# A transformer block with routed experts: PSUM shared out as three banks for the scores and three for the exponents, halves in place of whole steps, gate and up in one product, the router spread over more slots

## The diff under test

1. *Three banks per kind.* Bank 0 and bank 3 always hold the first head of a step, of the scores and of the exponents; the second head's bank alternates, 1 and 2, 4 and 5 (`bank_of`). Each maximum and each exponential is now two instructions of 512 columns, one for each head, and each counts by itself. PE waits until the first half of the step before is through, for the scores as for the exponents.
2. *x in front of the maximum.* `take_x1` stands at slot 10, t = 2 in front of the reductions.
3. *The router.* Its first 16 operations stand at every second spot from slot 6 to slot 13, the last two at slot 15; ACT's exponential for it goes from slot 10 to slot 14. `LATE` takes four slots more, so it is 32 tiles long, and `POOL_PLACE` of the last batch moves from tile 30 to tile 34.
4. *Merged gate and up.* The two weights stand in one tensor, and one matmul of 2 x 176 columns takes the place of two.

```diff
 XT_BANK, GU_BANK, HT_BANK, Y_BANK = 0, 1, 3, 4
-EXP_AREA = 2
+SCORE_BANK, EXP_BANK = 0, 3
...
-        + [(NB + 1, k) for k in range(6, 12)] + [None, None, (NB + 2, 2)])
+        + [(NB + 1, k) for k in range(6, NH)] + [None, None, (NB + 2, 2)])
...
+def bank_of(first, side, step):
+    return first + 1 + step % 2 if side else first
...
-                    wait(pe, maxes_done, lambda n: 2 * GROUP * (NG * n + g + 1), n, d)
+                    wait(pe, maxes_done, lambda n: 4 * GROUP * (NG * n + g + 1), n, d)
...
-                            wait(pe, maxes_done, lambda b: STEPS * b + step + AHEAD_STEPS - 1, b, d)
+                            wait(pe, maxes_done, lambda b: 2 * (STEPS * b + step + AHEAD_STEPS) - 1, b, d)
...
-                                mm = pe.matmul(ps[:, 2 * half + side, :], q_st[bs % 2][rows, js, P * t:P * (t + 1)],
+                                mm = pe.matmul(ps[:, bank_of(SCORE_BANK, side, step), :], q_st[bs % 2][rows, js, P * t:P * (t + 1)],
...
-                            wait(pe, exps_done, lambda b: STEPS * b + step, b, d)
+                            wait(pe, exps_done, lambda b: 2 * (STEPS * b + step) - 1, b, d)
...
-                                mm = pe.matmul(ps[:, 2 * EXP_AREA + side, :], k_st[b % 2][rows, j, P * t:P * (t + 1)],
+                                mm = pe.matmul(ps[:, bank_of(EXP_BANK, side, step), :], k_st[b % 2][rows, j, P * t:P * (t + 1)],
...
-                for i, w in enumerate((wg_t, wu_t)):
-                    mm = pe.matmul(ps[:, GU_BANK + m % 2, INTER * i:INTER * (i + 1)], x_t[m % 2],
-                                   w[:, :, :].rearrange("p c h -> p (c h)")[:, bass.ds(e * INTER, INTER)],
-                                   start=True, stop=True)
-                mm.then_inc(gu_ready, 1)
+                pe.matmul(ps[:, GU_BANK + m % 2, 0:2 * INTER].rearrange("p (a h) -> p a h", a=2), x_t[m % 2],
+                          wgu_t[:, :, :, :].rearrange("p a c h -> p a (c h)")[:, :, bass.ds(e * INTER, INTER)],
+                          start=True, stop=True).then_inc(gu_ready, 1)
...
-                            act.activation(probs[:, g % 2, pair_at:pair_at + 2, S * t:S * (t + 1)],
-                                           ps[:, 2 * EXP_AREA:2 * EXP_AREA + 2, :], ACT.Exp, scale=SCALE).then_inc(exps_done, 1)
+                            for side in range(2):
+                                act.activation(probs[:, g % 2, pair_at + side, S * t:S * (t + 1)],
+                                               ps[:, bank_of(EXP_BANK, side, step), :], ACT.Exp, scale=SCALE).then_inc(exps_done, 1)
...
-                    if k == 10 and 0 <= b - 2 < NB:
+                    if k == 14 and 0 <= b - 2 < NB:
...
-            ROUTER_AT = ([BATCH_TILES + 27 + i for i in range(16)] + [BATCH_TILES + 46, BATCH_TILES + 47]
+            ROUTER_AT = ([BATCH_TILES + 27 + 2 * i for i in range(16)] + [BATCH_TILES + 61, BATCH_TILES + 62]
...
+                        x1 = misc_at(b, k, 0) if t == 2 else None
+                        if x1 and x1[0] == "x1":
+                            take_x1(x1[1], d)
...
-                            dve.tensor_reduce(maxes[g % 2][:, :, hh // 2, tile:tile + 1], ps[:, 2 * area:2 * area + 2, :],
-                                              AX.X, ALU.max).then_inc(maxes_done, 1)
+                            for side in range(2):
+                                dve.tensor_reduce(maxes[g % 2][:, side, hh // 2, tile:tile + 1],
+                                                  ps[:, bank_of(SCORE_BANK, side, step), :], AX.X, ALU.max).then_inc(maxes_done, 1)
...
-                        if other and other[0] == "x1":
-                            take_x1(other[1], d)
-                        elif other and other[0] == "o":
+                        if other and other[0] == "o":
```

More of the change, by code:

```diff
@@ L203, in adaln_block @@
         row_s = sb("row_s", [NB, ROW_N])
-        wg_t = sb("wg_t", [P, NC, P])
-        wu_t = sb("wu_t", [P, NC, P])
+        wgu_t = sb("wgu_t", [P, 2, NC, P])
         wd_t = sb("wd_t", [HALF, 2 * NE, D])
@@ L829, in weigh_values @@
                     if hh == 0:
-                        wait(pe, exps_done, lambda b: 2 * GROUP * (NG * b + g), b, d)
+                        wait(pe, exps_done, lambda b: 4 * GROUP * (NG * b + g), b, d)
                         wait(pe, pv_taken, lambda b: NG * b + g - 1, b, d)
@@ L869, in _ @@
             pe.wait_ge(map_step, MAP_STEPS)
-            pe.wait_ge(exps_done, STEPS * NB)
+            pe.wait_ge(exps_done, 2 * STEPS * NB)
             def turn_rows(m, q, d):
@@ L976, in ffn_weights @@
                     act.wait_ge(setup_filled, SETUP_FFN + i + 1)
-                    act.copy((wg_t, wu_t, wd_t)[w][:, c0:c0 + n, :].rearrange("p k d -> p (k d)"),
+                    act.copy((wd_t if w == 2 else wgu_t[:, w, :, :])[:, c0:c0 + n, :].rearrange("p k d -> p (k d)"),
                              ps[0:width, (SETUP_FFN + i) % 2, 0:P * n]).then_inc(setup_drained, 1)
@@ L1260, in slot @@
                                 wait(dve, h2_ready, lambda b: b - 1, b, d)
+                        x1 = misc_at(b, k, 0) if t == 2 else None
+                        if x1 and x1[0] == "x1":
+                            take_x1(x1[1], d)
                         if looks and t % 2 == 0:
                             step, tile = 2 * k + t // 2, 2 * (hh % 2) + t // 2
-                            area = step % 2
                             if hh == 0 and t == 0 and s >= 0:
```

## The computation

```python
sa, ca, ga, sb, cb, gb = ...                      # of silu(c) @ wmod, ga and gb kept off zero
h = layernorm(x) * (1 + ca) + sa
q, k, v = h @ Wq.T + bq, h @ Wk.T + bk, h @ Wv.T + bv
attn = softmax(q @ k.T / sqrt(8))                 # per head, 512 x 512
x = x + ga * ((attn @ v) @ Wo.T + bo)
h = layernorm(x) * (1 + cb) + sb
scores = h @ gate_w.T                             # 8 experts
topk_probs, topk_idx = softmax(top_k(scores, 2))
y = sum over the two experts e: gating[e] * (silu(h @ wg[e].T) * (h @ wu[e].T)) @ wd[e].T
out = x + gb * y
```

## Where the time went without the edit

| | |
|---|---|
| three runs: median (lowest to highest) | 1164.21 us (1160.67 to 1167.68) |
| the profiled execution: time, span of its instructions | 1163.8 us, 1161.6 us |
| busy, share of the span | PE 85%, DVE 74%, ACT 68%, POOL 58% |
| chain that ended last, by engine | PE 60%, ACT 15%, issue 10%, DVE 7%, SP's queue 3%, DMA 3% |
| the same by line, the first four | L835 18%, L1038 14%, L817 11%, L808 8% |
| mean granted TensorE clock | 0.966 of full speed |

### Profiler output for the unedited kernel

How to read it: one execution, slowest core, us unless ns; L and a number is a source line. 1 busy time by engine, 2 the same in 40 slices (tenths; PEclk the granted TensorE clock), 3 DMA queues, 4 the chain that set the end, 5 groups by cost and what they waited for, 6 DMA issues and landing times.

```text
span 1161.6 us, 24273 instructions
## 1 busy us (share of the span) xinstructions
PE 985.4 (85%) x6746; PEld 458.0 (39%) x6747; DVE 865.3 (74%) x1586; ACT 794.5 (68%) x1296; POOL 677.7 (58%) x938
## 2 busy tenths in 40 slices
PE   4778889899898989989898988989788989799990
PEld 2212223223232332323232332323225888689980
DVE  7867788798888979888887978888842554355555
ACT  2367788788778878778787777878675655355550
POOL 6414162857567484856648485664436877765663
PEclk9779999999999999999999999999999999899995
DMA  8211121313112121211122121212022333455566
GB/s 254 76 53 39 38 66 37 84 52 103 51 57 65 56 81 35 83 51 56 52 69 81 35 81 44 65 41 71 11 60 66 81 87 82 123 159 156 168 228 222
DMA packets 98602, 96.32 MB, mean 83 GB/s; under 512 B 21861, under 2 KB 77778, under 8 KB 98514
## 3 DMA queue, kind: packets, MB, share of 16 engines
q1 hardware_dynamic: 89810, 77.34, 23.7%
q0 software_dynamic: 8704, 17.97, 4.5%
HBM read 40.91 MB, written 28.60 MB: 60 GB/s over the span
## 4 chain that ended last, share of the span: by engine, by line
PE 60%; ACT 15%; issue 10%; DVE 7%; SPq 3%; DMA 3%; DVEq 1%; POOL 0%; ACTq 0%
PE ps L835 18%; ACT probs L1038 14%; PE ps L817 11%; PE ps L808 8%; PE ps L883 7%; PE ps L900 5%; PE ps L892 3%; DVE maxes L1267 2%; PE ps L742 1%; PE ps L739 1%; PE ps L737 1%; PE ps L767 1%; PE ps L876 1%; DMA ys_d<-probs,k_st 1%; PE ps L757 1%
## 5 line engine op out<-in xcount | busy, mean ns | idle before, releaser
L1267 DVE TENSOR_REDUCE maxes<-ps 128x2 f32<-128x1024 f32 x512 | 614.3, 1221 | 121.9 <-PE ps L808 116.7
L1038 ACT ACTIVATE probs<-ps 128x1024 f32<-128x1024 f32 x512 | 524.0, 1023 | 152.9 <-PE ps L817 151.0
L835 PE MATMUL ps<-probs,v_aug 128*32 128x512 f32 x2048 | 273.3, 606 | 0.8 <-ACT o_aug L1034 0.8
L817 PE MATMUL ps<-q_st,k_st 64*128 64x512 bf16 x1024 | 200.1, 387 | 79.2 <-ACT probs L1038 77.7
L808 PE MATMUL ps<-k_st,q_st 62*128 62x512 bf16 x1024 | 203.5, 394 | 10.2 <-DVE maxes L1267 9.2
L1493 POOL TENSOR_TENSOR shift_h<-shift_n,one 16x128 bf16<-16x128 f32 x64 | 24.9, 389 | 234.7 <-ACT shift_n L1017 234.7
L1539 POOL DMA_INDIRECT xs_d<-h,rows_o x128 | 125.2, 978 | 35.9 <-issue 35.9
L1388 DVE COPY probs<-ps 88x256 f32<-88x256 f32 x144 | 60.4, 420 | 110.2 <-PE ps L892 107.8
L808 PEld LDWEIGHTS ps<-k_st,q_st 62*128 62x128 bf16 x1024 | 49.3, 93 | 234.8 <-DVE maxes L1267 133.5
L817 PEld LDWEIGHTS ps<-q_st,k_st 64*128 64x128 bf16 x1024 | 50.9, 93 | 175.9 <-ACT probs L1038 147.0
L900 PE MATMUL ps<-wd_t,probs 88*128 x576 | 92.4, 284 | 0.0
(11 more groups left out here) (218 smaller groups left out, 1314.5 us busy)
## 6 DMA issues: line engine op xcount, KB each, us to landing
q_st<-q_parts SPq DMA_DIRECT2D x96, 128.0 KB, 2.4
k_st<-k_parts SPq DMA_DIRECT2D x96, 128.0 KB
probs<-ys_d SPq DMA_DIRECT2D x24, 256.0 KB, 3.3
q_st<-xs_d SPq DMA_DIRECT2D x72, 65.0 KB
k_st<-xs_d SPq DMA_DIRECT2D x72, 65.0 KB, 1.9
probs<-L_attn_x SPq DMA_DIRECT2D x4, 1024.0 KB, 8.9
x_r<-L_attn_x SPq DMA_DIRECT2D x16, 256.0 KB, 2.8
x_d<-x_s SPq DMA_DIRECT2D x16, 256.0 KB, 2.1
```

The lines of the kernel that those rows point to most:

```text
L817: mm = pe.matmul(ps[:, 2 * EXP_AREA + side, :], k_st[b % 2][rows, j, P * t:P * (t + 1)], q_st[b % 2][rows, j, :], start=True, stop=True)
L835: mm = pe.matmul(ps[VW * i:VW * (i + 1), PV_BANK, :], v_aug[bp % 2][:, hh, GROUP * gp + i, :], probs[:, gp % 2, i, S * hh:S * (hh + 1)], s ...
L1038: act.activation(probs[:, g % 2, pair_at:pair_at + 2, S * t:S * (t + 1)], ps[:, 2 * EXP_AREA:2 * EXP_AREA + 2, :], ACT.Exp, scale=SCALE).t ...
L1267: dve.tensor_reduce(maxes[g % 2][:, :, hh // 2, tile:tile + 1], ps[:, 2 * area:2 * area + 2, :], AX.X, ALU.max).then_inc(maxes_done, 1)
```

## Expected

The prediction took a loop between engines in the attention, PE and ACT sharing one exponent buffer, as the bound; -3.6 - 0.9 + 0.9 + 1.3 + 0.3 = -2.0 us a batch, 32 us with the ends, gave 1131 us, range 1108 to 1162.

## Timing with the edit

The edit saved 3.5% of the run time.

The changed kernel takes 1123.73 us (median of 4 runs, 1121.6 to 1126.49) against 1164.22 (1160.67 to 1167.68): a ratio of 0.9654, 95% interval 0.9614 to 0.9693. The forecast was 1131. The profiled execution has a span of 1119.4 us (before 1161.6).

The account below looks back on a forecast made before the run.

Parts of the forecast that it names:

- Exponents and scores in three banks: Attention loop: 11 of 16 even steps fall from 1.51 to 1.18 us, 3.6 us a batch gained.
- rival of no net effect: DVE's pair near 1.31 us, or lock and POOL's path eat 2 us more: 1161 us, chance 0.12.
- The add of x: DVE: the hT transposes' wait goes, 0.9 us gained; delayed reductions and statistics lose 0.9 us; the two cancel.
- The router and the lock: DVE beside POOL, slots 12 to 14: four router operations and the ranks product wait, 1.3 us a batch lost, bounds 0 and 2.7.
- POOL as the next one late: POOL's path to the second shift and its DMA becomes the limit and takes back 0.3 us a batch.
- My bound of up to 1.3 without the lock's delays: The most that POOL's path to the second shift could take back if the lock delayed nothing: 1.3 us.
- Merged gate and up: Gate and up products on PE: same columns streamed, halved weight loads already hidden, so 0 gained.
- The sign that I had named: Up passes taking less time together than before would show that weight loads weren't hidden.
- Ends: Batch -1's 16 score steps lose 1.2 us; the last 16 exponent steps gain about 3.5 us.
- lock free: Rival: router operations fall between POOL's instructions, 48.2 us a batch, 1115 us, chance 0.20.

Follow-up runs that it names:

- e6: The changed kernel with each maximum taken whole again, one instruction of 1024 columns over the same three banks; 1267.74 us, ratio 1.0891.
- e4: The changed kernel with x added behind the maximum again; 1125.87 us, ratio 0.9686.
- e3: The changed kernel with the router back at its old spots, slots 6 to 10; 1148.3 us, ratio 0.9867.
- e7: The changed kernel with the one added to the odds by a TENSOR_REDUCE in place of a TENSOR_SCALAR; 1124.38 us, ratio 0.9657.
- e10: The changed kernel with the odds by TENSOR_REDUCE, slot 0's shift split one POOL instruction earlier and PE transposing the copy done first; 1114.4 us, ratio 0.9579.
- e1: The kernel before with three banks per kind alone, the other three parts left out; 1148.03 us, ratio 0.9869.
- e8: e5 with exponentials by halves, banks 4 and 5 each refilled when its own half is read; 1178.88 us, ratio 1.012.
- e0: The changed kernel itself, unaltered, run again beside the partial ones on the same chip; 1125.94 us, ratio 0.9672.
- e5: The kernel before with x in front, the spread router and the merged product, without the three banks; 1155.14 us, ratio 0.9919.

## Review

### Why the prediction was right, and by how much not

The side, the range and the mechanism held; the forecast was 7 us too slow. By its own steps:

- **Exponents and scores in three banks**, 3.6 us a batch: the price of every piece stood (half maximum 0.68, half exponential 0.60, a pair about 1.2, a quick even step 1.18). Nine steps reach 1.18, not eleven: in step 0 a router operation stands behind the late maxima of step 31, and in step 22 one stands behind the add of x. That makes 3.1 us. `e6` shows that the halves of the maxima are needed as much as those of the exponentials. The Trainium skill's page "VectorE: DVE Perf Modes" (The TRN2 errata), from which the rival of no net effect had its estimate of 1.32 us a pair, differs from the trace, where four halves take 2.48; the measurement decides.
- **The add of x**, 0.9 gained and 0.9 lost: 1.09 and 0.62 in the ledger, and `e4` shows that the edit nets nothing. It also shows that not all of it is the edit's: its own share is 0.46 gained and 0.35 lost. The other 0.63 at step 22 came with the other parts, and the 0.28 lost at step 24 is there without it.
- **The router and the lock**, 1.3 lost: 0.8 in the ledger. This is the main term that was mis-sized. I had let four operations wait 0.55 each and the ranks products 0.8; of the operations either never waits and the copy hardly, the margin waits 0.5, the odds always 1.0, and the ranks products 0.6. The margin's wait and the ranks products' are nearly hidden: step 28 is 0.08 us longer, step 16 not at all, and 0.71 of the 0.8 is the odds. Before, it had all been hidden. What I had not priced at all is the alternative: at the old spots the same operations cost 2.0 us a batch more (`e3`), so the term that I counted as a price of the spreading is what is left after it has paid.
- **POOL as the next one late**, 0.3: 0.29 at step 7. My bound of up to 1.3 without the lock's delays was the right warning: `e7` took the largest of these delays away and got nothing, `e10` shows that POOL's path was the reason.
- **Merged gate and up**, 0: the time behind the last exponential is 284.0 and 284.2 us in the two kernels with separate products (before, `e1`). In the twelve with merged ones it is 279.7 to 284.7, among them 283.9 in `e6` and 284.7 in `e8`. These are single profiled executions, and the merge was not run alone, so the 2.5 us by which the changed kernel's end is shorter are not shown to be its gain. The sign that I had named did come: all up passes are busy 117.3 us after, and 142.0 before (74.1 for the first product, the row of before below, and the 67.9 of the earlier trace rows for the second; the idle 0.0 that I read there is that of the second alone):

```profile
L883 PE MATMUL ps<-wg_t,probs 128*128 x288 | 74.1, 340 | 8.9 <-issue 4.0 <-DVE probs L1392 2.8 <-ACT probs L1077 1.7
L887 PE MATMUL ps<-wgu_t,probs 128*128 x288 | 117.3, 489 | 9.2 <-issue 4.0
```

  But it does not mean what I said. In both traces the next product on PE starts 0.64 us after a tile's first up pass, and the next tile's up 1.41 us after it (medians over the tiles), so hardly any time was freed on PE.
- **Ends.** The lead lost 5.8 us in place of 1.2. PE has half its clock there, and I took the loop at full clock. Two of its score steps, and the window around them:

```profile
44.10 0.61 PE L813 MATMUL ps<-k_st,q_st 62*128 62x512 bf16 x2 [0.79 <-DVE maxes L1274]
45.50 0.61 PE L813 MATMUL ps<-k_st,q_st 62*128 62x512 bf16 x2 [0.79 <-DVE maxes L1274]
```

```profile
40.00:60.00 20.00, 13.03 (x35) 3.06 (x34) 16.07 (x26) 3.70 (x5) 7.36 (x9) 0.50 0.07 9
```

  A score step there takes 1.40 us, by the loop over PE and DVE, and before it took 1.13, by DVE alone, which could run ahead; sixteen times 0.27 is 4.3 of the 5.8. Batch 0 gave 6.2 us (53.7 to 47.5) where I had 2.0, so the two errors cancel; that is luck. I had not seen either, and no run takes batch 0 apart. The last 16 steps gained 4.2 us (23.0 to 18.7) where I had 3.5, and batch 15 loses 2.7 at its start, where DVE makes the first half's map (steps 0 to 2 take 7.47 us, before 4.76) with no slack to hide it; step 3 gives 0.9 of it back.
- **The loop** was not in the prediction: its turns cost 0.7 us each at steps 0 to 2 in the profiled execution and up to 2.2 in another, and steps 24, 28 and 31 cost 0.33 in every batch of it.

In sum: 36.0 us over batches 1 to 14 are 2.6 a batch, against 2.0. The terms that I had too high stand on both sides, 0.45 in the gain of the banks and 0.8 in the losses of the router and of x, so the batch came out nearer than its parts. Of the rivals, "lock free" at 48.2 us a batch lay nearest to the 48.5 measured, though the lock is there: its price was 0.8 and not 1.3, and the odds hid most of POOL's.

### What to carry to other kernels

Taking a buffer from the idle side of a loop to give it to the bound side makes every small thing on the first engine count: price those at their new spots and at their old ones, before judging either. Where two waits stand one behind the other in a cycle, an experiment that removes one can show next to nothing; remove both before calling either harmless. And a loop's turn, a burst of small operations or a start at half clock that was free under slack has to be looked up again once the slack is gone. And when a run changes two things at once, compare each step with the run that changed one of them alone, before putting a gain or a loss down to either.

### What the runs showed of the hardware

- A DVE instruction with one SBUF input can be held until POOL's instruction ends, depending on its kind: the TENSOR_SCALAR on 4 columns took 1.14 us beside POOL's 1.16, a TENSOR_REDUCE on the same data at the same place 0.15. The Trainium skill's page "SBUF — State Buffer" (Who interferes with whom) exempts an instruction with at most one SBUF input only outside the modes that use both ports. The trace agrees with that split, though it does not show which mode the instruction ran in.
- ACT stood 1.5 to 1.9 us at the turns of the loop in the changed kernel, in `e0` and in `e10`, and not in the kernel before, where steps 0 to 2 take 4.80 us with a turn and 4.76 without; written out, it is gone. In `e5` it is DVE that stands there, 1.9 to 2.0 us. What the engine waits for is not in the profile.
- The two products on different rows of the array take 0.38 us when they start together, and 0.87 when the second waits for its own exponential (`e8`).
